# Normalised rows turned by transposing transfers, in place of TensorE and ScalarE

### What does this kernel compute?

```python
x = x + layernorm(attention(layernorm(x), Wq, Wk, Wv, Wo))   # window and sinks
x = x + layernorm(ffn(layernorm(x), fast_b, w_fc, w_proj, u, v, gate))

def ffn(x, ...):
    h = bitlinear(x, w_fc) + gate * (x @ v.T @ fast_b.T @ u.T)
    r = maximum(h, 0.0)
    return bitlinear(r * r, w_proj)
# bitlinear: weights rounded to -1, 0, 1 with a scale for each output row
# x is (2, 16384, 1024), hidden width 4096
```

### What was edited?

For tiles 1 to 7 SyncE issues one transposing transfer for each normalised block, from `xn` straight to its quarter of `xnT`, ahead of the load of a later block. The first of a tile waits until `fc` of the tile before has ended. `fc` waits for the transfers in place of ScalarE's copies, and the normalisation waits for the transfer of two blocks earlier before it writes `xn` again. The 28 turns and 28 copies of these tiles are gone; the four of tile 0 stay. 

```diff
--- before.py
+++ after.py
@@ -209,6 +209,7 @@
         d_stg = [sem(f"d_stg{i}") for i in range(NSLOT)]
         d_tr = [sem(f"d_tr{i}") for i in range(3)]
         d_xs = [sem("d_xs0"), sem("d_xs1")]
+        d_xt = [sem("d_xt0"), sem("d_xt1")]
         d_xr = [sem("d_xr0"), sem("d_xr1")]
         d_out = [sem("d_out0"), sem("d_out1")]
         d_row = sem("d_row")
@@ -320,8 +321,16 @@
 
             def after_norm1(i):
 
-                if i + 2 < NI and i > 3:
-                    sync.wait_ge(v_xn, i + 1)
+                if i >= NI:
+                    return
+                sync.wait_ge(v_xn, i + 1)
+                if i % NSUB == 0:
+                    sync.wait_ge(p_fc, HCN * (i // NSUB))
+                s = i % NSUB
+                sync.dma_start_transpose(
+                    xnT3[:, :, s * 128:s * 128 + 128], xn[i % 2][:]
+                ).then_inc(d_xt[i % 2], 16)
+                if i + 2 < NI:
                     load(xs[i % 2], i + 2, d_xs[i % 2])
 
             def after_norm2(i):
@@ -766,7 +775,8 @@
             for j in range(NTILE):
                 i = NSUB * j
                 if j > 0:
-                    te.wait_ge(a_xt, i + 4)
+                    te.wait_ge(d_xt[0], 32 * j)
+                    te.wait_ge(d_xt[1], 32 * j)
                     for hc in range(HCN):
                         fc(j, hc)
                         if hc % 4 == 3:
@@ -775,11 +785,7 @@
                     if j > 0:
                         proj(i + s, 0)
                         attend(proj_step(j, s, 0))
-                    if j + 1 < NTILE and s == 3:
-                        turn(i + 7)
                     proj(i + s, 1)
-                    if j + 1 < NTILE and s < 3:
-                        turn(i + 4 + s)
                     attend(proj_step(j, s, 1))
 
 
@@ -1045,8 +1051,6 @@
                             rstd1(i + 7)
                     if j > 0:
                         attend(proj_step(j, s, 0))
-                    if more:
-                        turned(i + 4 + s)
                     if s < 3:
                         rstd2(i + s)
                     attend(proj_step(j, s, 1))
@@ -1083,8 +1087,10 @@
             def apply1(i):
 
                 ve.wait_ge(a_x1, i + 1)
-                if i > 1:
+                if 1 < i < 6:
                     ve.wait_ge(p_xt, i - 1)
+                elif i > 1:
+                    ve.wait_ge(d_xt[i % 2], 16 * (i // 2 - 2))
                 ve.tensor_scalar(xn[i % 2][:], rows1(i),
                                  mv1[:, 2 * i:2 * i + 1], rs1[:, i:i + 1],
                                  ALU.subtract, ALU.mult).then_inc(v_xn, 1)
```

### Where does the old version spend its time?

The page is one execution under the profiler, slowest core; times in us unless marked ns, Lnnn a source line. Parts: engine busy times, 40 slices in busy tenths (PEclk is TensorE's granted clock), DMA queues, the critical chain, the costliest instruction groups (busy, mean ns, idle before and its releaser), DMA issues.

```text
span 1131.9 us, 16149 instructions; the slowest of 8 cores (1122.7 to 1131.9 us)
## 1 busy us (share of the span) xinstructions
PE 1054.5 (93%) x5477; PEld 494.7 (44%) x5477; DVE 577.5 (51%) x904; ACT 411.8 (36%) x761; POOL 15.9 (1%) x33
## 2 busy tenths in 40 slices
PE   3788848978999999999999999999999999999997
PEld 1222335534444444544445444454445444444443
DVE  3888789676334443454435353444435554444333
ACT  4677699324322243213422144212422243114300
POOL 0000000000000000000000000000000000000000
PEclk9988968989999999999999999999999999999999
DMA  8999997483113212231022310341005210221011
GB/s 256 209 235 226 215 232 204 117 204 113 20 38 96 91 38 38 75 106 62 1 57 67 120 38 1 93 131 60 16 19 124 101 38 1 79 70 38 1 59 54
DMA packets 61172, 105.99 MB, mean 94 GB/s; under 512 B 37261, under 2 KB 37517, under 8 KB 61092
## 3 DMA queue, kind: packets, MB, share of 16 engines
q1 hardware_dynamic: 57124, 92.63, 29.2%
q0 software_dynamic: 3728, 12.25, 6.1%
q10 hardware_dynamic: 240, 0.07, 0.0%
HBM read 87.79 MB, written 17.31 MB: 93 GB/s over the span
## 4 chain that ended last, share of the span: by engine, by line
PE 85%; DVE 5%; issue 4%; DMA 3%; ACT 1%; SPq 1%; DVEq 0%; ACTq 0%; POOLq 0%
PE fcb L449 37%; PE pjp L463 35%; PE xp L463 1%; PE xp L503 1%; PE xp L601 1%; PE xp L562 1%; PE fcb L463 1%; PE pt L433 1%; DMA r<-x 1%; DVE below L1188 1%; DMA stg<-wpj 1%; PE pjp L514 1%; DMA lrow<-ctx 1%; DMA xy<-wpj 1%; PE xp L651 0%
## 5 line engine op out<-in xcount | busy, mean ns | idle before, releaser
L449 PE MATMUL fcb<-xnT,Sfc 128*128 128x512 bf16 x2048 | 466.1, 386 | 6.0 <-DVE r L1136 3.9
L463 PE MATMUL pjp<-Spj,r 128*128 128x512 fp8e4 x1920 | 426.6, 381 | 0.0
L449 PEld LDWEIGHTS fcb<-xnT,Sfc 128*128 128x128 bf16 x2048 | 197.4, 99 | 254.5 <-issue 33.4
L463 PEld LDWEIGHTS pjp<-Spj,r 128*128 128x128 bf16 x1920 | 185.8, 98 | 222.3 <-issue 8.0
L1136 DVE TENSOR_TENSOR r<-fcb,rpp 128x512 bf16<-128x512 f32 x224 | 154.5, 691 | 242.9 <-ACT rpp L827 242.5
L827 ACT ACTIVATE rpp<-fcb,hsc 128x512 f32<-128x512 f32 x224 | 153.5, 687 | 222.3 <-PE fcb L449 220.2
L1108 DVE TENSOR_TENSOR xy<-pjp,oscb 128x512 f32<-128x512 f32 x60 | 41.3, 689 | 162.0 <-PE pjp L463 161.9
L816 ACT ACTIVATE xnT<-pt 128x1024 bf16<-128x1024 bf16 x32 | 32.7, 1020 | 138.4 <-PE pt L433 138.3
L799 ACT ACTIVATE lv<-mv,cvecs 128x1 f32<-128x1 f32 x64 | 18.8, 293 | 153.2 <-DVE mv L1081 86.0
L1113 DVE BATCH_NORM_STATS2 s<-xy 128x6 f32<-128x512 f32 x64 | 44.4, 694 | 9.4 <-DVE xy L1108 6.0
L1130 DVE TENSOR_TENSOR xy<-xy 128x1024 f32<-128x1024 f32 x32 | 39.1, 1223 | 4.3 <-DVE xy L1122 4.3
(11 more groups left out here) (143 smaller groups left out, 608.4 us busy)
## 6 DMA issues: line engine op xcount, KB each, us to landing
out<-xy SPq DMA_DIRECT2D x32, 512.0 KB, 3.0
xy<-x SPq DMA_DIRECT2D x31, 512.0 KB, 4.3
xs<-x SPq DMA_DIRECT2D x29, 512.0 KB, 4.5
xy<-wfc SPq DMA_DIRECT2D x16, 512.0 KB, 5.5
xy<-wpj SPq DMA_DIRECT2D x13, 512.0 KB, 5.7
stg<-wpj SPq DMA_DIRECT2D x11, 512.0 KB, 5.1
stg<-wfc SPq DMA_DIRECT2D x10, 512.0 KB, 5.2
xs<-wpj SPq DMA_DIRECT2D x8, 512.0 KB, 6.4
```

What stands on the lines that cost most here:

```text
L449: mm = te.matmul(fcb[n % 3][:, 0:TT], s_fc[:, dci * HF + hc * 128:dci * HF + hc * 128 + 128], xnT[:, dci * TT:(dci + 1) * TT], start=(dci ...
L463: mm = te.matmul(dst, r2[:, hc * TT + s * 128:hc * TT + s * 128 + 128], s_pj[:, hc * D + half * 512: hc * D + half * 512 + 512], start=(hc ...
```

### How long did it take before?

| what | before |
|---|---|
| time, median of 3 runs | 1131.83 us (1131.32 to 1132.46) |
| the profiled execution | 1133.4 us, span of its slowest core 1131.9 us |
| spans of the 8 cores | 1122.7 to 1131.9 us, mean granted clock 0.969 to 0.973 |
| TensorE (PE) busy | 1054.5 us, 93% |
| VectorE (DVE) busy | 577.5 us, 51% |
| ScalarE (ACT) busy | 411.8 us, 36% |
| chain that ended last | PE 85%, DVE 5%, issue 4%, DMA 3% |
| DMA | 61,172 packets, 105.99 MB, mean 94 GB/s |

### What happened to the run time?

Faster: a run takes 0.95% less time than it did.

The changed kernel takes 1120.84 us (median of 4 runs, 1119.1 to 1121.83) where the kernel before takes 1131.57 us (median of 4, 1128.91 to 1132.46): 10.7 us less. The ratio is 0.9905, 95% interval 0.9893 to 0.9917. The profiled execution took 1121.12 us, the span of its slowest core 1119.5 us (all cores 1113.4 to 1119.5 us).

A forecast was written before the change was run, and what follows sets the result against it. The prediction took TensorE to bound the kernel from tile 2 on. It summed 1131.8 - 12 (24 turns) - 0.5 (tile 1's turns) to about 1119.5 us, range 1113 to 1127 us with a chance of 8 in 10.

The forecast's parts named there:

- TensorE bounds tiles 1 to 7: From tile 2 on, TensorE's matmul groups of about 7 us, set end to end, form the chain of waits.
- the turns of tiles 2 to 7 lie on the path: Each of the 24 turns of tiles 2 to 7 stands in TensorE's chain with 0.45 to 0.55 us.
- 24 times 0.5 us, 12 us: Tiles 2 to 7: removing 24 turns from TensorE takes 12 us off the path.
- the four turns of tile 1 bring 0 to 2 us: Stage of tile 0: TensorE can lead by up to 3 us, VectorE and a load take most back; 0 to 2 us.
- ScalarE's copies are off the path: The 28 copies removed from ScalarE are off the path.
- the transfers land in time: End of a tile's projections: the last transfer has 20 us where it needs about 8.
- its 20 us: From a tile's last rows normalised at 498.4 us to the last projection half's end at 518.4 us.
- The loss feared: Hidden layer of each of seven tiles waits some 3 us for late transfers, 21 us against 12 saved: 1141 us; slower 0.07.

### Why the time fell by 10.7 us, and where the prediction stood

The main cause: each turn of a block of rows was 8 matmuls of 128 columns in TensorE's chain, and from tile 1's projections on that chain has no gap. 24 turns stood in it with 0.448 us each: a stage with four turns went from 65.08 to 63.29 us. From tile 1's projections to the last matmul this gives 10.0 of the 10.7 us; the other 0.7 us is within the interval of the ratio (9.4 to 12.1 us). With all turns put back on TensorE, while the transfers did the work and ScalarE's copies stayed out, the kernel took as long as before (ratio 1.0003, 0.9993 to 1.0012), and the stretch from tile 1's projections to the end was 798.4 us again, where the change had made it 788.4.

The Trainium skill ("TensorE: Matmul & The Clock Gate", section "Wait — 56ns, not 53.3ns?") gives 55.6 ns from start to start of matmuls with 128 columns at the full clock. Eight of them are 0.445 us, an estimate by that page, and the trace agrees: 0.45 us in the chain.

- **That TensorE bounds tiles 1 to 7, and the turns of tiles 2 to 7 lie on the path: right.** The stages of tiles 1 and 3 to 6 each fell by 1.79 us, and no `fc` stage moved by more than 0.02 us, but for tile 1's, which belongs to the next points.
- **The size of that term, 24 times 0.5 us, 12 us: 2 us too high.** Of the two pieces read in the chain before, 0.45 and 0.55 us, the lower was the true price (24 times 0.448 is 10.8 us). The piece of 0.55 us was followed by a group of 6.91 us; without the turn the same group takes 7.01 us, so 0.1 us of the piece belonged to its neighbour. A further 0.8 us was lost in tile 2, whose stage fell by 1.02 us and not by 1.79. There TensorE now arrives 0.61 us ahead of a softmax on VectorE; before, the turn in that place covered the wait. With the turns put back the stage is 65.10 us and the wait is hidden; with neither turns nor transfers it is 63.58 us, against 64.06 us with the transfers. The trace has these 0.48 us in VectorE's waits ahead of the softmax: two of 0.86 us where the kernel without transfers, with one semaphore less to wait for, has 0.79 us, and one of 0.52 us between two of its own instructions where that kernel has 0.17 us. Why the last one differs isn't settled.
- **That the four turns of tile 1 bring 0 to 2 us (0.5 us in the sum), since VectorE and a load take TensorE's lead back: right, at the low end.** `fc` of tile 1 starts 3.1 us sooner and lasts 3.1 us longer; the two stages take 108.0 us before and 108.4 after, a difference within their spread over the cores. Putting these four turns alone back left the two stages at 108.1 us and the ratio at 0.9903. The lead goes to VectorE's own sequence: it begins to square the first block of tile 1 at 47.5 us from the start of tile 0's projections before the change and at 47.6 us after it, and TensorE waits for it. The fourth load of attention rows is part of that sequence in both kernels (VectorE waits for it up to 3.0 us before and 2.8 us after). With five of the six loads left out the two stages fell to 106.5 us with the change and to 107.7 us without it, so without the load these turns would bring 1.1 us.
- **That ScalarE's copies are off the path: right.** 28 copies of 1.02 us left it, and with the turns back and the copies still out nothing was gained.
- **That the transfers land in time: right from tile 2 on, and only just for tile 1.** They took 4.1 us in the median and 8.7 at most on the slowest core, with 19.9 us between the issue of the last one in tile 2's projections and the next `fc`. The prediction read its 20 us in such a later tile. In tile 1 the last transfer was issued 6.4 to 7.7 us before `fc`, and on two of the eight cores `fc` waited for it, 0.86 and 0.53 us, in the stage in which VectorE takes such time back anyway. Without any transfer the kernel had the ratio 0.9906, with them 0.9905. The 1,056 packets of each cost TensorE nothing where it bounds: stages of the same matmuls are 63.29 us long either way.
- **The loss feared, 3 us of waiting in each of seven tiles for 1141 us in all: not seen,** since from tile 2 on the last transfer of a tile is issued 16 to 22 us ahead of the next `fc`.

The prediction's sum, 1131.8 - 12 - 0.5, is 1119.3 us and not 1119.5. Its saving of 12.5 us compares with 10.7 us measured and 10.0 us seen in the stages: the term of the 24 turns was 2 us too high, and that of tile 1's four turns 0.5 us.

The Trainium skill ("VectorE: DVE Perf Modes", section "Rules for kernel authors") advises TensorE for a 128x128 transposition whose target may be PSUM, and the transposing DMA otherwise. Here `fc` reads the turned rows from SBUF, so the rule taken at its word points to the transfer, and the measured time agrees. Latency would have pointed the other way, 0.6 us for a turn and 1.0 us for its copy against 4.1 us for a transfer in these traces; it did not count, since TensorE was the bound and from tile 2 on the next `fc` came 16 us or more after the last transfer's issue.

### What carries over to other kernels?

Where TensorE's groups stand end to end, a transposition costs it its share of the chain of waits, here 0.45 us for 128x1024 elements where its own duration reads 0.61 us; a transfer that does the same in 4 us is free when its consumer comes much later. Count only the turns of stages where TensorE is the last to be ready: a lead won where it waits for another engine anyway is handed back at the next such wait. And look at what the removed work was covering: here one turn had hidden a wait for a small step of the attention, and taking it away uncovered 0.61 us.

### What did the runs show of the hardware?

The stretch in which TensorE bounds the kernel has the same length to 0.1 us on all eight cores and in separate kernels (798.4 us in all three with the turns of tiles 2 to 7 on TensorE: the kernel before, the changed kernel with all turns put back, and the kernel before with one load of attention rows). All the spread between cores comes from the stages before it.

A waiting TensorE was slow afterwards. Core 1 of the changed kernel, the stage of tile 0's projections (stretch, its length, PE busy, granted clock, DMA share, GB/s):

```profile
240.50:245.60 5.10, 5.10 (x24) 1.00 0.99 225
245.70:251.20 5.50, 0.00 (x0) 0.96 1.10 338
251.20:252.30 1.10, 1.01 (x9) 0.50 1.13 424
252.30:254.30 2.00, 2.00 (x6) 0.53 0.54 92
254.30:258.50 4.20, 4.20 (x20) 1.00 0.91 331
258.50:261.90 3.40, 0.05 (x1) 0.87 0.08 31
261.90:267.80 5.90, 5.88 (x20) 0.50 0.26 92
267.80:274.00 6.20, 6.20 (x32) 1.00 0.02 3
```

After an idle time of 5.5 us the granted clock was 0.50 to 0.53 for the next 3.1 us, and after one of 3.4 us it was 0.50 for 5.9 us: 1.2 in place of 2.4 GHz. Half of the 5.9 us, about 3 us by that estimate, is lost to the second of them on this core, whose two stages took 110.7 us where the median core took 108.4. The second drop came on cores 1 and 6 only; the other six had none, and lost the lead all the same. So the drop adds to the time of the slowest core, but it isn't what takes the lead back. The kernel before has it too, on one core, the one with 111.2 us.

A transposing transfer of 128x1024 bf16 between two places in SBUF needed 1.22 us of the issuing queue and 4.1 us to land in the median, a little less than a load of rows with twice the bytes (5.1 us in the median).
